# A mixture-of-experts start-up with the row map made apart from the gates, and the first weight splits shared with ScalarE

## The edit

The row map's product has 24 columns in place of 70. The gates' two tables are built after the row numbers are read, and TensorE multiplies them in the middle of the first tile; the one-hot tables stand in buffers that no early weight piece uses. ScalarE rounds the first four pieces, and takes the high half of x from PSUM instead of from its own copy, ahead of that copy in the first tile.

```diff
                   ("expert_id", E), ("step128", E), ("upto", E * E), ("tile_id", ST),
-                  ("minus_lane", P), ("token", T), ("spare", 3 * ST + 1)):
+                  ("minus_lane", P), ("token", T), ("spare", ST + 1)):
     TABLES[_name] = (_at, _n)
...
     t["token"] = P * np.arange(T)[None] + p[:, None] - B * S
-    t["spare"] = np.concatenate([np.broadcast_to(B * S + p[:, None], (P, ST)), np.zeros((P, 2 * ST + 1))], axis=1)
+    t["spare"] = np.concatenate([np.broadcast_to(B * S + p[:, None], (P, ST)), np.zeros((P, 1))], axis=1)
     return np.concatenate([np.asarray(t[n], np.float32).reshape(P, -1) for n in TABLES], axis=1)
...
 
-        lane_hot = w2h[:, 0:4, :].rearrange("p a (b n) -> p (a b) n", n=P)
-        tile_hot = core.rows[:, 4, 0:2 * T * ST].rearrange("p (i m) -> p i m", m=ST)
-        TOLD = 3 * ST + 1
-        told = w2l[:, 0:3, :].rearrange("p a d -> p (a d)")[:, 0:2 * T * TOLD].rearrange("p (i c) -> p i c", c=TOLD)
+        hot, values = (hh, hl) if n else (sb("hot", [P, 2 * T, P], F32R), sb("values", [P, 2 * T, P], F32R))
+        lane_hot = hot[:, 0:2 * T, :]
+        tile_hot = core.rows[:, 7, 0:2 * T * ST].rearrange("p (i m) -> p i m", m=ST)
+        row_told, gate_told = values[:, 0:2 * T, 0:ST + 1], values[:, 0:2 * T, ST + 1:3 * ST + 1]
         gate_part = [sb(f"gate_part{n}", [P, T, 2], F32R) for n in range(2)]
...
         pads_set, picked, scanned, counted = sem("pads_set"), sem("picked"), sem("scanned"), sem("counted")
-        mapped, map_made, rows_known, gates_known = sem("mapped"), sem("map_made"), sem("rows_known"), sem("gates_known")
+        mapped, map_made, rows_known = sem("mapped"), sem("map_made"), sem("rows_known")
+        gates_told, gates_made, gates_known = sem("gates_told"), sem("gates_made"), sem("gates_known")
         bias_in, mixed, mixT_made, mixT_copied, b2_made, b2_added = (
...
         piece_in = [sem(f"piece_in{r}") for r in range(RING)]
-        split = sem("split")
+        split, first_high = sem("split"), sem("first_high")
         rows_in, xT_made, xh_made, xl_made = sem("rows_in"), sem("xT_made"), sem("xh_made"), sem("xl_made")
...
                 dve.tensor_scalar(core.gate[:], core.gate[:], scale, None, ALU.mult)
-                dve.drain()
-            else:
-                dve.drain()
-            dve.tensor_copy(gate_part[0][:], core.gate[:])
-            dve.tensor_scalar(told[:, :, 3 * ST:TOLD], core.gate[:].rearrange("p t k -> p (t k)").unsqueeze(2), 0.0, None, ALU.mult)
-            dve.drain()
-            dve.tensor_tensor(gate_part[1][:], core.gate[:], gate_part[0][:].bitcast(F32), ALU.subtract)
+            dve.tensor_scalar(row_told[:, :, ST:ST + 1], tab("tile_id")[:, 0:2 * T].unsqueeze(2), 0.0, None, ALU.mult)
             dve.wait_ge(counted, 1)
...
             dve.drain()
-            dve.tensor_tensor(told[:, :, 0:ST], tile_hot, row_part[:].unsqueeze(2).to_broadcast([P, 2 * T, ST]), ALU.mult)
-            for c, part in enumerate(gate_part):
-                dve.tensor_tensor(told[:, :, ST * (c + 1):ST * (c + 2)].rearrange("p (k t) m -> p k t m", k=2),
-                                  tile_hot.rearrange("p (k t) m -> p k t m", k=2),
-                                  part[:].bitcast(F32).rearrange("p t k -> p k t").unsqueeze(3).to_broadcast([P, 2, T, ST]), ALU.mult)
+            dve.tensor_tensor(row_told[:, :, 0:ST], tile_hot, row_part[:].unsqueeze(2).to_broadcast([P, 2 * T, ST]), ALU.mult)
             for k in range(2):
...
             dve.tensor_scalar(core.expert_of[:], owner[:], float(E - 1), None, ALU.min)
+            dve.tensor_copy(gate_part[0][:], core.gate[:])
+            dve.drain()
+            dve.tensor_tensor(gate_part[1][:], core.gate[:], gate_part[0][:].bitcast(F32), ALU.subtract)
             dve.wait_ge(map_made, 1)
             dve.tensor_copy(core.row_of[:], RP[:, 1, 0:ST]).then_inc(rows_known, 1)
-            dve.tensor_copy(core.gate_of[:], RP[:, 1, ST:2 * ST])
             dve.drain()
-            dve.tensor_tensor(core.gate_of[:], core.gate_of[:], RP[:, 1, 2 * ST:3 * ST], ALU.add).then_inc(gates_known, 1)
+            for c, part in enumerate(gate_part):
+                op = dve.tensor_tensor(gate_told[:, :, ST * c:ST * c + ST].rearrange("p (k t) m -> p k t m", k=2),
+                                       tile_hot.rearrange("p (k t) m -> p k t m", k=2),
+                                       part[:].bitcast(F32).rearrange("p t k -> p k t").unsqueeze(3).to_broadcast([P, 2, T, ST]), ALU.mult)
+            op.then_inc(gates_told, 1)
             if biased:
...
                         dve.wait_ge(h_made if is_w1 else y_part, before * NC + (c + 1))
-                    dve.tensor_copy(high, stage[:, q % RING])
-                    dve.drain()
+                    if first and q < RING:
+                        dve.wait_ge(first_high, q + 1)
+                    else:
+                        dve.tensor_copy(high, stage[:, q % RING])
+                        dve.drain()
                     dve.tensor_tensor(low, stage[:, q % RING], high.bitcast(F32), ALU.subtract).then_inc(split, 1)
             splits(0, True)
+            dve.wait_ge(gates_made, 1)
+            dve.tensor_copy(core.gate_of[:], RP[:, 1, 0:ST])
+            dve.drain()
+            dve.tensor_tensor(core.gate_of[:], core.gate_of[:], RP[:, 1, ST:2 * ST], ALU.add).then_inc(gates_known, 1)
             with dve.Fori(1, E) as e:
...
             def low_x(m):
+                pool.wait_ge(xf_made, m + 1)
                 pool.wait_ge(xh_made, m + 1)
...
         def _(act):
-            def x_T(m):
-
+            def high_x(m):
+                act.wait_ge(xT_made, m + 1)
+                act.activation(xh[:].rearrange("p k n -> p (k n)"), XP[:, 0, :], ACT.Copy).then_inc(xh_made, 1)
+
+            def copy_x(m):
                 act.wait_ge(xT_made, m + 1)
...
 
-            def high_x(m):
-                act.wait_ge(xf_made, m + 1)
-                act.activation(xh[:].rearrange("p k n -> p (k n)"), xf, ACT.Copy).then_inc(xh_made, 1)
-
             def ahead(m, c, e):
                 if opens_next(m, c):
-                    x_T(m + 1)
+                    copy_x(m + 1)
                 act.wait_ge(h_made, NC * m + c + 1 + NC)
...
                     wait_count(act, y_added, 16 * m)
+                    if isinstance(m, int) and m == 0:
+                        act.wait_ge(gates_known, 1)
                     act.wait_ge(y_part, NC * m + 2 * NC)
...
             act.sem_inc(y_copied, 1)
+            for q in range(RING):
+                is_w1, c, k = piece(q)
+                act.wait_ge(piece_in[q], 16)
+                act.activation(w1h[:, k:k + 2, 512 * c:512 * c + 512], stage[:, q], ACT.Copy).then_inc(first_high, 1)
             if biased:
...
                 act.wait_ge(bias_in, 32)
-            act.wait_ge(gates_known, 1)
-            x_T(0)
             high_x(0)
+            copy_x(0)
             run_tiles(act, lambda m: act.value_load(core.expert_of[0:1, ds(m, 1)], min_val=0, max_val=E - 1) if biased else None,
...
             pe.matmul(RP[:, 0, 0:TE + E], tab("ones"), flat(scan[3][:, 3:3 + T + 1, :]), start=False, stop=True).then_inc(counted, 1)
-            pe.matmul(RP[:, 1, 0:TOLD], tab("ident"), tab("spare"), start=True, stop=False)
+            pe.matmul(RP[:, 1, 0:ST + 1], tab("ident"), tab("spare"), start=True, stop=False)
             for i in range(2 * T):
...
                     pe.wait_ge(mapped, i // T + 1)
-                op = pe.matmul(RP[:, 1, 0:TOLD], lane_hot[:, i, :], told[:, i, :], start=False, stop=(i == 2 * T - 1))
+                op = pe.matmul(RP[:, 1, 0:ST + 1], lane_hot[:, i, :], row_told[:, i, :], start=False, stop=(i == 2 * T - 1))
             op.then_inc(map_made, 1)
...
 
+            def gates():
+                pe.wait_ge(gates_told, 1)
+                for i in range(2 * T):
+                    op = pe.matmul(RP[:, 1, 0:2 * ST], lane_hot[:, i, :], gate_told[:, i, :], start=(i == 0), stop=(i == 2 * T - 1))
+                op.then_inc(gates_made, 1)
+
             def middle(m, c, e):
+                if isinstance(m, int) and m == 0 and c == 0:
+                    gates()
                 pe.wait_ge(h_copied, NC * m + c + 1)
```

## What the kernel has to compute

```python
# second mixture (the first adds biases, an eps in the norm and 0.3 as scale)
logits = jnp.einsum('nc,ec->ne', xf, router_w)
probs = jax.nn.softmax(logits, axis=-1)
top_w, top_i = jax.lax.top_k(probs, TOP_K)
top_w = top_w / jnp.sum(top_w, axis=-1, keepdims=True)
comb = jnp.einsum('nk,nke->ne', top_w, jax.nn.one_hot(top_i, E, dtype=xf.dtype))
h = jax.nn.gelu(jnp.einsum('nc,ech->enh', xf, w1), approximate=False)
y = jnp.einsum('enh,ehc->enc', h, w2)
out = jnp.einsum('ne,enc->nc', comb, y)
```

## The kernel as it stood

| | before |
|---|---|
| median of 3 runs | 2014.82 us (2012.39 to 2015.34) |
| profiled execution | 2012.89 us, span 2011.1 us |
| PE busy | 1794.6 us (89%) |
| DVE, ACT, POOL busy | 942.5, 618.0, 505.9 us |
| first mixture, from 893 to 913 us: PE busy, granted clock | 16.14 of 20 us, 0.74 |
| second mixture, from 1425 to 1452 us: PE busy, DVE busy, granted clock | 17.39 and 25.78 of 27 us, 0.69 |
| second mixture, from 1672 to 1800 us: PE busy, granted clock | 128.00 of 128 us, 1.00 |

### One profiled run, no edit

One profiled execution on the slowest core, in us unless ns is written; L12 is line 12 of the kernel. 1 busy time (PEld: TensorE's weight loads), 2 busy tenths in 40 slices (PEclk: granted clock), 3 DMA queues, 4 the chain that ended last, 5 costly groups with the idle time before them and its releaser, 6 DMA issues. The chain is left out here.

```text
span 2011.1 us, 38810 instructions
## 1 busy us (share of the span) xinstructions
PE 1794.6 (89%) x14828; PEld 1334.5 (66%) x14829; DVE 942.5 (47%) x1496; ACT 618.0 (31%) x1294; POOL 505.9 (25%) x394
## 2 busy tenths in 40 slices
PE   7999999999967787769999986678599999999997
PEld 5777777777634444457888852335488888888885
DVE  2444444444424535455646403635807483866810
ACT  2433333333211010015555531112133333333332
POOL 1111111111000001005656530000134443443432
PEclk9999999999978887759999987979699999999998
DMA  7211111010030000045556726450716364654612
GB/s 242 84 43 32 42 42 42 31 42 31 2 118 3 3 22 2 13 147 161 169 167 170 239 68 245 175 188 21 239 38 193 102 192 117 197 170 136 198 21 58
DMA packets 112037, 211.45 MB, mean 105 GB/s; under 512 B 8680, under 2 KB 29288, under 8 KB 111920
## 3 DMA queue, kind: packets, MB, share of 16 engines
q1 hardware_dynamic: 101648, 186.10, 27.3%
q0 software_dynamic: 10304, 24.12, 6.4%
HBM read 188.89 MB, written 23.40 MB: 106 GB/s over the span
## 5 line engine op out<-in xcount | busy, mean ns | idle before, releaser
L1368 POOL TENSOR_TENSOR x_hl<-rows,x_hh 128x512 fp32r<-128x512 f32 x138 | 193.1, 1399 | 262.0 <-ACT x_hh L1412 261.2
L1492 PE MATMUL x_YP<-x_w2l,x_hh 128*128 128x512 f32 x552 | 229.2, 415 | 5.5 <-DVE x_w2l L1321 4.9
L1470 PE MATMUL x_HP<-x_w1l,x_xh 128*128 128x512 f32 x552 | 221.5, 401 | 3.9 <-ACT x_xh L1391 2.4
L1493 PE MATMUL x_YP<-x_w2h,x_hh 128*128 128x512 f32 x552 | 217.9, 395 | 0.0
L1471 PE MATMUL x_HP<-x_w1h,x_xh 128*128 128x512 f32 x552 | 217.4, 394 | 0.0
L1319 DVE CAST x_w1h<-x_stage 128x1024 fp32r<-128x1024 f32 x96 | 107.5, 1120 | 227.7 <-PE x_HP L1475 226.0
L1397 ACT ACTIVATE rows<-x_HP 128x512 f32<-128x512 f32 x138 | 82.5, 598 | 371.4 <-PE x_HP L1475 371.3
L308 POOL TENSOR_TENSOR c_ctxl<-c_raw,c_ctxh 128x1024 fp32r<-128x1024 f32 x30 | 71.1, 2372 | 389.3 <-ACT c_ctxh L464 389.3
L1475 PE MATMUL x_HP<-x_w1h,x_xl 128*128 128x512 f32 x552 | 149.8, 393 | 0.0
L1496 PE MATMUL x_YP<-x_w2h,x_hl 128*128 128x512 f32 x552 | 149.5, 393 | 0.0
L1321 DVE TENSOR_TENSOR x_w1l<-x_stage,x_w1h 128x1024 fp32r<-128x1024 f32 x96 | 126.8, 1321 | 7.2
(11 more groups left out here) (269 smaller groups left out, 3153.6 us busy)
## 6 DMA issues: line engine op xcount, KB each, us to landing
x_stage<-in_w SPq DMA_DIRECT2D x192, 512.0 KB, 4.1
l_ctxT<-in_ctxT SPq DMA_DIRECT2D x32, 516.0 KB, 8.8
c_raw<-in_ctxT SPq DMA_DIRECT2D x32, 512.0 KB, 3.7
l_ctxn<-in_ctx SPq DMA_DIRECT2D x32, 512.0 KB, 7.1
c_maskt<-in_mask SPq DMA_DIRECT2D x8, 514.0 KB, 4.3
rows_out<-rows SPq DMA_DIRECT2D x16, 256.0 KB, 2.3
sums<-x SPq DMA_DIRECT2D x2, 2048.0 KB, 12.6
s_wqkv<-in_wqkv SPq DMA_DIRECT2D x1, 3072.0 KB, 10.2
```

Of the source, the lines that this page charges most:

```text
L1368: pool.tensor_tensor(hl[:, 4 * c:4 * c + 4, :].rearrange("p k n -> p (k n)"), g[c % 2], hh[:, 4 * c:4 * c + 4, :].rearrange("p k n -> p (k ...
L1470: pe.matmul(HP[:, c % 2, :], xh[:, k, :], w1l[:, k, cols], start=(k == 0), stop=False)
L1492: pe.matmul(YP[:, 0, :], hh[:, k, :], w2l[:, k, :], start=(k == 0), stop=False)
L1493: pe.matmul(YP[:, 0, :], hh[:, k, :], w2h[:, k, :], start=False, stop=False)
```

## A guess before measuring

TensorE sets a running mixture's pace, so only the two start-ups can move the end. Terms in the second mixture were summed to about 5 us, the first put at about 1 us: 2009 us, range 2004.5 to 2013.

## Measured

The kernel needs nearly the same time, 0.25% less.

The changed kernel takes 2008.67 us (median of 20 runs, 2004.48 to 2014.02), the kernel before 2014.31 us (20 runs, 2009.39 to 2019.17): ratio 0.9975, 95% interval 0.9965 to 0.9985, so 5.6 us less at the medians. The profiled execution took 2005.82 us, span 2004.0 us.

What follows compares the result with a forecast made beforehand.

Steps and rivals of the forecast that it cites:

- the tenth split: Second mixture, the weight split TensorE awaits before its first w2 product: to come 3 to 4.5 us earlier.
- the start of the splits: Second mixture, VectorE: splits start some 0.8 us earlier, as the gate tables move behind the row numbers, costing about 1 us.
- the casts: Second mixture: four casts of 0.7 us leave VectorE for the idle ScalarE, 2.8 us more.
- the ring of stage buffers: Second mixture: after the fourth piece VectorE meets weight pieces that have only just landed, about 1 us lost.
- slow clock: Second mixture, TensorE: the shorter wait spares part of the stretch with 0.43 us matmuls, not 0.23: 0 to 2.4 us, taken as 1.2.
- A narrower map: Row map: sixteen matmuls taking 3.63 us go from 70 to 24 columns, 0.6 us saved.
- TensorE's first product: Start of a mixture: row map 1.5 us and high half 0.6 us earlier bring it forward by 2.1 us.
- The first mixture: Its rows bind, not the splits: starts 2.1 us earlier, pays 2 us of gates, half in existing gaps; about 1 us gained.
- The gates' sixteen products: TensorE: some 2 us, placed where it waited; the slower case has 0.2 us each, 3.4 us in both mixtures, giving 2018 us.
- Steady tiles: Tiles after the start-ups keep their time; the high half costs as much read from PSUM as from SBUF.

## Review

### Why the prediction was right, and where its steps missed

The forecast of 2009 us, faster, came true: 2008.67 us, 5.6 us under the kernel before (3.0 to 7.1 us by the 95% interval). The cause that it named held; that the sum met the number is in part luck.

The main cause is that ScalarE, idle there, makes the first four weight pieces' high halves in the second mixture. With that alone (gates back in the row map; the high half of x also from PSUM) the second mixture took 593.7 us from its first counting product to the end, with the whole change 593.2, before 598.7; with the gates' move and the PSUM read but VectorE casting, 599.1. VectorE's first four splits (a cast to the high half and a subtraction for the low one each) shrank from 8.7 us to 4.6, and the tenth split, for which TensorE waits with its first w2 product, came 4.1 us earlier. The shorter wait kept TensorE at full clock behind it, which is worth 2.4 us more; about 1 us of the 6.5 was lost again by the end.

Step by step:

- The first w2 product waits for the tenth split, which was to come 3 to 4.5 us earlier: it came 4.07 us earlier. But the forecast's own terms, 0.8 us for the start of the splits and 2.8 for the casts less 1 for the ring of stage buffers, add up to 2.6 us, under its range. Measured, the start of the splits gives 0.5 us, four splits of 1.16 us in place of 1.90 give 3.0, and the ring takes 1.3 back (VectorE waited 1.53 us for the fifth piece, before 0.25 for the eighth): 2.2 us. The term that was missing stands beside GpSimd's subtractions: before, a cast and two subtractions of VectorE ran there and took about 2.9 us more than undisturbed ones; in the changed kernel a cast did, and one more a little, 1.2 us. These 1.7 us make it 3.9 of the 4.07 us. In the four traced kernels with VectorE casting this excess up to the tenth split is 2.9 to 3.1 us, in the four traces with ScalarE casting 0.1 to 1.5; no run moved GpSimd's work, so this term is read from the traces and not tested.
- The shorter wait was to spare 0 to 2.4 us of slow clock, taken as 1.2: the mechanism held, the term was half of what it is. Before, TensorE idled 4.87 us and ran the next 14 instructions at a granted clock of 0.50 in 5.5 us; with a wait of 1.82 us it ran them at 1.00 in 3.1 us. Five products put into the idle time of the old kernel's wait, their result unused, brought the same 2.4 us there with the w2 product no earlier.
- A narrower map was to save 0.6 us: missed. Sixteen products of 24 columns took 3.59 us, of 70 columns 3.63, so 0.04 us, both at half clock. The sixteen products of 46 columns later, at full clock, took 1.86 us, half as much. From 24 to 70 moving columns the time does not follow them. By the Trainium skill, page "TensorE: Matmul & The Clock Gate", section "LDWEIGHTS (loading the stationary operand)", a weight load takes its time by the stationary operand's columns; its formula gives 107 ns for 128, an estimate. The full-clock stretch comes near, 1.86 / 16 = 0.116 us from one load and product to the next; at half clock the trace shows twice that, 0.224 us, and the trace decides.
- The splits were to start 0.8 us earlier for the gates' move: about right as a size (first subtraction 0.6 us earlier with the move alone), but it reached nothing. With the move alone the w2 product started 35.08 us after the mixture's first counting product, before 35.02: the lead went into a longer wait for the eighth piece, 0.79 us in place of 0.25.
- TensorE's first product was to come 2.1 us earlier: 1.80 us in the second mixture, 1.46 in the first. In the second it ends in the wait for the splits, so it is no part of the gain.
- The first mixture was to gain about 1 us: not shown. Its first product came 1.46 us earlier and the gates put 1.86 us on TensorE. From its first counting product to its first bias product the old start-up took 308.3 to 311.8 us in three traces, the new one 308.4 to 310.3 us; the kernel with the first mixture alone changed was not faster (ratio 1.0015, 0.9997 to 1.0033), and that with the second alone was (0.9967, 0.9951 to 0.9984). Whether the first mixture gives or costs some tenths stays open.
- The gates' sixteen products were to cost some 2 us, or 3.4 us at 0.2 us each if the forecast came out slower (sixteen such make 3.2): they took 1.86 us a mixture, 0.116 us each, as TensorE was at full clock there.
- Steady tiles were to keep their time: held within 0.02 us a tile.

So the total came out right with misses that cancel: the clock gave 1.2 us more and GpSimd's overlap 1.7 us, while the narrower map and the first mixture's 1 us do not show and about 1 us of the second mixture's lead at the second tile (6.5 us) was gone at the end (5.5 us), which no step had.

### What to carry to other kernels

When one engine has a row of work in front of the engine that sets the pace, move a part of each item to an idle engine: four casts of 0.7 us were worth 5 us here, 2.4 of them because the wait that they shortened had also brought the clock down. Moving a step from ahead of a stage to behind it pays only if the stage's last input comes sooner; look for the input that comes last before and after, here the tenth weight split and not the row numbers. Before counting on a narrower product, see whether its time follows the moving columns at all.

### What the runs showed that was not expected

- A layer that the change does not touch, between the two mixtures, took 223.6 to 230.1 us in the eight traces, more than the whole gain. Single runs can't rank such kernels; a stretch counted from an event inside it could: from its first counting product to the end the second mixture took 592.6 to 593.7 us with the casts on ScalarE and 598.7 to 599.1 without (596.9 with products put into the wait).
- VectorE's cast of a piece takes 0.69 us alone; in the changed kernel one that began at 1438.61 us, while a GpSimd subtraction ran from 1438.12 to 1439.84, took 1.78 us. By the Trainium skill, page "GPSIMD Engine Reference", section "1. Specifications", GpSimd shares its SBUF interfaces with VectorE, and VectorE's instructions in a two-port mode or with two SBUF inputs contend for them. The trace agrees for the subtractions, which have two SBUF inputs; a cast has one, and no run here shows in which mode it ran. Overlap alone is not enough: in the changed kernel a subtraction from 1437.47 to 1438.70 us, already running when GpSimd's began at 1438.12, took its usual 1.23 us. In the traces the order decides: over the whole trace of the kernel before, all 83 of VectorE's casts and subtractions of pieces that began inside a GpSimd subtraction took over 0.2 us longer than usual, and of the 97 that were running when one began 88 took their usual time (the other nine had begun while GpSimd issued a gather). Three instructions paid for it ahead of the first w2 product; VectorE's and GpSimd's timeline, second mixture of the kernel before:

```profile
1430.81 1.68 POOL L1355 TENSOR_TENSOR x_xl<-rows,x_xh 128x512 fp32r<-128x512 f32 x1 [4.85 <-ACT x_xh L1391]
...
1431.41 2.16 DVE L1321 TENSOR_TENSOR x_w1l<-x_stage,x_w1h 128x1024 fp32r<-128x1024 f32 x1
...
1439.52 0.69 DVE L1319 CAST x_w1h<-x_stage 128x1024 fp32r<-128x1024 f32 x1 [0.25 <-DMA x_stage<-in_w]
...
1442.20 1.22 DVE L1321 TENSOR_TENSOR x_w2l<-x_stage,x_w2h 128x1024 fp32r<-128x1024 f32 x1
...
1443.34 1.78 DVE L1319 CAST x_w2h<-x_stage 128x1024 fp32r<-128x1024 f32 x1
...
1445.19 2.16 DVE L1321 TENSOR_TENSOR x_w2l<-x_stage,x_w2h 128x1024 fp32r<-128x1024 f32 x1
```

An undisturbed subtraction takes 1.23 us; from 1442.21 to 1446.27 GpSimd made two subtractions in a row. The second trace of the changed kernel met almost none of it up to its tenth split (0.1 us), and there the first w2 product came 30.40 us after the first counting product and not 30.95.
